# A GRU recurrence: the reset gate's matmuls split by the step's place in the loop body

### Which function is being tuned?

```python
def step(H, xs):
    xz, xr, xh = xs                       # x @ Wx*.T + bx*, known before the recurrence
    Z = sigmoid(xz + H @ Whz.T + bhz)
    R = sigmoid(xr + H @ Whr.T + bhr)
    H_tilda = tanh(xh + R * H @ Whh.T + bhh)
    H_new = Z * H + (1.0 - Z) * H_tilda
    Y = H_new @ Whq.T + bhq
    return (H_new, Y)
out = x + transpose(Ys)
```

### What was edited?

The list `AHEAD` says which blocks of r are done on zh at the end of the step before, and completed with u. For u = 0, the step behind the loop's jump, it stays one block. For u = 1, 2 and 3 it becomes three: (k, o) = (0, 0), (1, 0), (1, 1). Only (0, 1) is done on h. So such a step has seven r blocks, three on zh, three on u and one on h, in place of five. TensorE waits for the second half of h only ahead of z. On VectorE the product r h waits for r, and for h behind it.

```diff
-AHEAD = ((1, 0),)
+AHEAD = [((1, 0),)] + [((0, 0), (1, 0), (1, 1))] * (SLOTS - 1)
...
+
                     for k in range(K):
-                        dve.wait_ge(s_h[k], t + 1)
                         dve.wait_ge(s_r[k], t + 1)
+                        if u > 0:
+                            dve.wait_ge(s_h[k], t + 1)
...
-            for k, o in AHEAD:
+            for k, o in AHEAD[0]:
                 r_part(0, k, o, h_sb[:, k, SLOTS - 1])
...
-                    pe.wait_ge(s_u[1], t + 1)
-                    r_part(u, 1, 0, u_sb[:, 1])
-                    pe.wait_ge(s_h[0], t + 1)
-                    r_part(u, 0, 0, old[:, 0]).then_inc(s_r_ps[0], 1)
-                    r_part(u, 0, 1, old[:, 0])
-                    pe.wait_ge(s_h[1], t + 1)
-                    r_part(u, 1, 1, old[:, 1]).then_inc(s_r_ps[1], 1)
+                    if u == 0:
+                        pe.wait_ge(s_u[1], t + 1)
+                        r_part(u, 1, 0, u_sb[:, 1])
+                        pe.wait_ge(s_h[0], t + 1)
+                        r_part(u, 0, 0, old[:, 0]).then_inc(s_r_ps[0], 1)
+                        r_part(u, 0, 1, old[:, 0])
+                        pe.wait_ge(s_h[1], t + 1)
+                        r_part(u, 1, 1, old[:, 1]).then_inc(s_r_ps[1], 1)
+                    else:
+                        pe.wait_ge(s_u[0], t + 1)
+                        r_part(u, 0, 0, u_sb[:, 0])
+                        pe.wait_ge(s_u[1], t + 1)
+                        r_part(u, 1, 0, u_sb[:, 1]).then_inc(s_r_ps[0], 1)
+                        r_part(u, 1, 1, u_sb[:, 1])
+                        pe.wait_ge(s_h[0], t + 1)
+                        r_part(u, 0, 1, old[:, 0]).then_inc(s_r_ps[1], 1)
 
                     if s == 0:
                         pe.wait_ge(s_seed_c, t + 1)
                     x_piece(q, N, pieces[0])
+                    if u > 0:
+                        pe.wait_ge(s_h[1], t + 1)
                     for o in range(K):
...
-                    for k, o in AHEAD:
+                    for k, o in AHEAD[(u + 1) % SLOTS]:
                         r_part((u + 1) % SLOTS, k, o, zh_sb[:, k])
```

### What does the profiler show before the change?

One profiled execution on the slowest core, in us unless ns is written; L12 is line 12 of the kernel. 1 busy time (PEld: TensorE's weight loads), 2 busy tenths in 40 slices (PEclk: granted clock), 3 DMA queues, 4 the chain that ended last, 5 costly groups with the idle time before them and its releaser, 6 DMA issues.

```text
span 555.5 us, 90106 instructions
## 1 busy us (share of the span) xinstructions
PE 541.3 (97%) x41140; PEld 481.0 (87%) x41140; DVE 317.9 (57%) x1929; ACT 329.1 (59%) x1800; POOL 0.2 (0%) x4
## 2 busy tenths in 40 slices
PE   6599999999999999999999999999999999999997
PEld 6588888888888888888888888888888888888886
DVE  1265565565565565565565565565565565556554
ACT  2356656656656656656656656656656656656654
POOL 0000000000000000000000000000000000000000
PEclk9899999999999999999999999999999999999999
DMA  5111111111111111111111111111111111111111
GB/s 166 28 47 44 51 47 44 51 47 45 50 46 46 50 46 47 49 45 47 50 44 47 51 43 47 51 43 47 51 43 47 52 43 47 52 43 47 52 43 48
DMA packets 57880, 27.64 MB, mean 50 GB/s; under 512 B 6928, under 2 KB 56976, under 8 KB 57872
## 3 DMA queue, kind: packets, MB, share of 16 engines
q1 hardware_dynamic: 56736, 26.63, 17.1%
q10 hardware_dynamic: 1136, 0.89, 0.5%
HBM read 18.98 MB, written 8.52 MB: 50 GB/s over the span
## 4 chain that ended last, share of the span: by engine, by line
PE 97%; issue 2%; ACT 0%; DVE 0%; DVEq 0%; ACTq 0%
PE r_ps L239 35%; PE c_ps L239 28%; PE z_ps L239 24%; PE y_ps L239 11%; ACT c_ps L151 0%; DVE u_sb L225 0%; DVE o_sb L209 0%; DVE h_sb L230 0%; ACT c_sb L186 0%; ACT r_ps L151 0%; ACT z_ps L151 0%; DVE ones_sb L197 0%; DVEq L208 0%; ACTq L160 0%
## 5 line engine op out<-in xcount | busy, mean ns | idle before, releaser
L239 PE MATMUL z_ps<-xt_sb,wx_sb 128*32 128x64 f32 x4128 | 163.1, 221 | 1.7 <-issue 1.7
L176 ACT ACTIVATE r_sb<-r_ps 128x32 f32<-128x32 f32 x512 | 91.3, 197 | 122.4 <-PE r_ps L239 122.4
L239 PE MATMUL c_ps<-xt_sb,wx_sb 128*32 128x64 f32 x4128 | 163.5, 222 | 0.0
L220 DVE TENSOR_TENSOR rh_sb<-r_sb,h_sb 128x32 f32<-128x32 f32 x512 | 90.0, 193 | 116.5 <-ACT r_sb L176 116.4
L239 PE MATMUL z_ps<-h_sb,whz_sb 128*32 128x32 f32 x8192 | 125.7, 199 | 1.4 <-issue 1.4
L239 PE MATMUL c_ps<-rh_sb,whh_sb 128*32 128x32 f32 x8192 | 126.0, 201 | 1.0 <-issue 1.0
L225 DVE SCALAR_TENSOR_TENSOR u_sb<-z_sb,c_sb 128x32 f32<-128x32 f32 x512 | 75.3, 188 | 72.7 <-ACT c_sb L186 72.7
L239 PEld LDWEIGHTS z_ps<-h_sb,whz_sb 128*32 128x32 f32 x8192 | 110.6, 109 | 1.5 <-issue 1.5
L239 PE MATMUL r_ps<-xt_sb,wx_sb 128*32 128x64 f32 x4128 | 107.3, 219 | 1.2 <-ACT c_ps L151 1.2
L186 ACT ACTIVATE c_sb<-c_ps 128x32 f32<-128x32 f32 x512 | 74.3, 197 | 56.4 <-PE c_ps L239 41.6
L239 PE MATMUL y_ps<-whq_sb,h_sb 128*32 128x128 f32 x2064 | 107.2, 275 | 0.3 <-DVE h_sb L230 0.3
(11 more groups left out here) (27 smaller groups left out, 357.5 us busy)
## 6 DMA issues: line engine op xcount, KB each, us to landing
xt_sb<-in_xt_dram SPq DMA_DIRECT2D x130, 64.0 KB, 1.7
xres_sb<-in_xr_dram SPq DMA_DIRECT2D x130, 64.0 KB, 1.8
out_dram<-o_sb SPq DMA_DIRECT2D x130, 64.0 KB, 1.6
wx_sb<-in_wx_dram SPq DMA_DIRECT2D x2, 256.0 KB, 3.4
wx_sb<-in_wx_dram ACTq DMA_DIRECT2D x1, 256.0 KB, 4.2
whz_sb<-in_whz_dram SPq DMA_DIRECT2D x1, 256.0 KB, 4.5
whr_sb<-in_whr_dram ACTq DMA_DIRECT2D x1, 256.0 KB, 5.1
whq_sb<-in_whq_dram SPq DMA_DIRECT2D x1, 256.0 KB, 5.9
```

The lines of the kernel that those rows point to most:

```text
L176: nc.scalar.activation(r_sb[:, o], r_ps[:, o, here], ACT.Sigmoid).then_inc(s_r[o], 1)
L220: nc.vector.tensor_tensor(rh_sb[:, k], r_sb[:, k], old[:, k], ALU.mult).then_inc(s_rh[k], 1)
L239: return nc.tensor.matmul(ps, weights, moving, start=start, stop=False, skip_group_check=True, **kw)
```

### How fast was the old version?

| | |
|---|---|
| median time of 3 runs | 557.21 us |
| profiled execution | 557.34 us, span 555.5 us |
| granted TensorE clock, mean | 0.996 of full speed |
| PE matmul busy | 541.3 us (97%) x41140 |
| PE weight load busy | 481.0 us (87%) x41140 |
| VectorE busy | 317.9 us (57%) |
| ScalarE busy | 329.1 us (59%) |

### What was expected?

The steady loop was taken as bound by a ring of work of about 2.08 us per step. Saving a net 0.07 us in 192 steps, 13 us, gave about 544 us, 8 times in 10 between 537 and 555.

### What happened to the run time?

Run time went down by 5.5%.

The changed kernel takes 527.01 us (median of 4 runs, 526.82 to 528.27), beside 557.86 us for the kernel before in the same comparison: a ratio of 0.9451, 95% interval 0.9428 to 0.9474. The direction was forecast; the size was not. 544 us were predicted, with 537 as the low end.

A forecast was written before the change was run, and what follows sets the result against it.

The forecast's parts named there:

- That TensorE had room at 97% busy: Steady loop: TensorE's weight loads sit idle 0.22 us before the block on u, 44.9 us over 192 steps.
- What the split saves: Three steps of four: r no longer waits for h, halves ready 0.11 us earlier; net 0.07 us, 192 times, 13 us.
- The step behind the jump stays as it is, and the other three gain by the split alone: Step behind the loop's jump unchanged; the other 192 of 256 steps gain 0.07 us each, 13 us.
- The way to a slower kernel: y already fills the idle stretch: two added blocks make 192 steps 0.03 us worse each, 563 us; chance of slower 0.13.

### Why the direction was right and the size was wrong

The prediction was 544 us, with 537 to 555 as its range; the kernel took 527.0, from 557.9 before. The cause of the 30.9 us is two separate savings in one ring of work (u, blocks of r on u, sigmoid of r, product r h, candidate, tanh, u), each about 0.07 us per turn, of which the prediction saw one. The larger one is the order of two waits on VectorE, which the change turned round. With only VectorE's part of the change the kernel took 539.3 us (18.9 less than before), with only the split of r 544.9 us (13.3 less).

- **That TensorE had room at 97% busy.** Right. The weight loads sat idle 44.9 us in 192 steps ahead of the block on u, and sit idle 13.7 us in 400 us after the change, which is what the step behind the jump has. Two more zh blocks per step fit in there.
- **What the split saves: a net 0.07 us in 192 steps, 13 us, 544 us in all.** Right in mechanism and in size: the split alone took 544.9 us. From u to the sigmoid of r it took 0.81 us before; after, 0.73 us in two of the three steps and 0.75 in the third, a mean saving of 0.074 us. The prediction said that r no longer waits for h there. One of its blocks still stands behind that wait, but h is there by the time its turn comes.
- **The step behind the jump stays as it is, and the other three gain by the split alone.** Wrong, and this is the step that failed. The change also writes VectorE's wait for r ahead of its wait for h. The prediction listed this edit nowhere in its sum, and so took it as free. It shortens all 256 steps, that behind the jump included: 2.08 us before, 2.01 after.
- **What that edit does.** Of the two waits in front of r h, the built program keeps the first written on the instruction and makes the other an instruction of its own ahead of it. Before, the late signal r was on the separate one. The product r h began 0.10 us behind the end of the sigmoid; with r on the instruction itself, 0.03 us. Exchanging the two waits and nothing else took the kernel from 558.2 to 541.1 us. 0.07 us times 256 is 18 us. The two rows of the trace before, sigmoid at 302.03 for 0.197 us and r h at 302.33, beside tanh and u with 0.03 us between them (303.07 and 0.197 us, then 303.30), held this 0.07 us for anyone who laid one pair of engines beside the other.
- **Why the separate wait costs that.** In the kernel before, the separate wait for r has a record of its own: it begins 0.036 us behind the end of the sigmoid, lasts 0.021 us, and r h begins 0.045 us behind its end, 0.102 us in all (medians over the passes). With the waits exchanged the separate record, now of the wait for h, lies 0.2 us ahead of the sigmoid's end, and r h begins 0.033 us behind the sigmoid. The Trainium skill, Perfetto Trace Analysis, DVE / Act Engine Instruction, says that an instruction is pushed into a hardware wait queue, where its semaphores are awaited, while the sequencer goes on to decode the next. By that, a product whose own wait is the late one stands ready in the queue, and behind a separate wait it is only handled once that wait is over. The records agree with it; what fills the 0.045 us they do not show.
- **The way to a slower kernel**, that y already fills the idle stretch, fell with the split alone: ordinary steps took 2.00 us in place of 2.08. Something like it is real in one place, though. With three blocks behind the jump as well, the kernel took 542.6 us in place of 527.0. There TensorE's sequencer has the loop's jump between y and the loads on u, 0.46 us from its start to the first of these loads, and two more blocks ahead of it moved that load from 0.38 to 0.60 us behind the start of u.
- **The start of the loop, which was not counted.** The sigmoid of the ninth step starts at 35.6 us before and at 38.0 after, though eight steps at the new pace are 1.0 us shorter. So some 3.4 us of the gain are lost there in these two traces. Why is open. TensorE's five gaps in the first pass add up to more (8.3 us of idle weight loads before, 9.7 after, between 10 and 30 us), but with the waits exchanged and TensorE's code as before they also add up to 9.7. And the profile has the granted TensorE clock at half, 1.2 GHz, for 3.4 us before (from 18.6 us) and for 6.8 us after (from 24.0 us).

### What carries over to other kernels?

In a recurrence, lay every hand-over between engines beside the others of its kind: one that takes 0.10 us from end to start where another takes 0.03 has a cause, and times 256 steps it is 18 us. Where a VectorE instruction has two waits, see in the built program which of them stands on the instruction, and make it the one whose signal comes last. When work is moved ahead of a wait to fill it, look whether the engine's sequencer has its loop jump to take in the same gap.

### What did the runs show of the hardware that was not expected?

**The jump of TensorE's sequencer** is 284 ns of register work and branch (32, 208 and 44 ns), and 0.46 us go by from its start to the first weight load behind it. With one block ahead of y there, that first load came 0.38 us behind the start of u, in place of 0.35 in the other steps of the kernel before, and the step took 2.08 us like them. With three blocks it came at 0.60 us, and the step took 2.20 us, where its neighbours took 1.93 and 1.95.

**The first pass through the loop body has five gaps of 1.0 to 2.2 us in either kernel, which fall together with packets of the instruction queue.** The chain that ended last in the changed kernel, 10 to 30 us (start us, us, what):

```profile
10.98 1.15 issue
...
13.79 1.68 issue
...
16.99 1.94 issue
...
20.59 2.15 issue
...
24.56 2.06 issue
```

and in the kernel before, in the same stretch:

```profile
10.24 1.41 issue
...
13.50 1.43 issue
...
16.54 2.13 issue
...
21.25 0.97 issue
...
24.08 1.69 issue
```

The DMA queue for instructions, 9 to 30 us of the changed kernel (packets, MB, share of 16 engines):

```profile
q8 instruction: 6, 0.10, 1.9%
```

In the kernel before it moved 5 packets, 0.08 MB, in that stretch, and both pages have but one more for the whole span, so no later pass fetches anything to speak of. The Trainium skill, Runtime: NRT & Kernel Launch, Instruction fetch mechanics, has instructions fetched in blocks of 16 KiB, which agrees with 0.10 MB in 6 packets, and calls the cost mostly hidden. In both traces each of the five gaps begins 0.2 to 1.3 us behind the start of such a packet. If the gaps are the fetches, the cost was not hidden on the first pass. That they are is read from their falling together and wasn't tried.
